# Output products of the last four row tiles cut in two parts, dense products in halves of 64 columns, and x tiles loaded first

### Which function is being tuned?

```python
xn = layernorm(x)                                  # x: (8, 2048, 1024) f32
q, k, v = split(xn @ w_qkv)                        # 16 heads of 64
q, k = rope(q), rope(k)                            # heads with pi bit only
s = q @ k.T / 8 - e * |i - j| / xi + causal        # decay in heads with e bit
attn = softmax(s) @ v @ w_o
gate = softmax(xn @ gate_w.T)                      # 8 experts of rank 16
ffn = xn @ weight.T + (1/16) * sum_e gate_e * lora_V_e @ (lora_U_e @ xn)
y = x + attn * silu(ffn)
```

### What does the change do?

- Every dense piece becomes two matmuls of 64 weight columns each, into the two halves of the same bank.
- The output products of row tiles 12 to 15 are two units each: "w" with pairs 0 to 5, whose product with the gate is added onto x in a buffer of its own (the place of xnT), and "o" with pairs 6 and 7. PAIR_PIECES gives 69 pieces for 62 to each pair of the last chunk. The last additions of tiles 12 to 14 are GpSimd's.
- The last unload of psO goes: Ln reads the denominators, and the last normalization the numerators, from their banks. The other unloads signal each bank by itself, and TensorE waits for each bank by itself.
- The decay row is loaded as two rows of 1 KB in a cleared tile, for a full one of 128 rows; the first weights are issued as x tiles land; the tables are made after the first eviction, and their broadcast after the transposes.

```diff
     c["c_iota"] = iota.astype(np.float32)
-    row = np.zeros((128, CW), dtype=np.float64)
-    row[0] = row[64] = 8.0 * (CW - 1 - np.arange(CW))
+    row = 8.0 * (CW - 1 - np.arange(CW, dtype=np.float64)).reshape(1, CW)
     c["c_row"] = row.astype(ml_dtypes.bfloat16)
...
     for j in range(12, NT):
+        yield "w", j, 0
+        yield "w", j, 1
+    for j in range(12, NT):
         yield "o", j, 0
...
-PIECES = {"q": 8, "k": 8, "v": 8, "g": 2, "f": 9, "o": 8}
+PIECES = {"q": 8, "k": 8, "v": 8, "g": 2, "f": 9, "o": 8, "w": 6}
 UNIT_AT = {u: n for n, u in enumerate(all_units())}
-UNIT_END = list(np.cumsum([PIECES[u[0]] for u in all_units()]))
+UNIT_END = list(np.cumsum([2 if u[0] == "o" and u[1] >= 12 else PIECES[u[0]] for u in all_units()]))
 PROLOGUE = 8 * 8
...
 NSTEP = 320
-PAIR_PIECES = (40, 24, 25, 62)
+PAIR_PIECES = (40, 24, 25, 69)
 FIRST = (10, 6, 6, 10)
...
+    def part_buf(j):
+        lo = 2048 * (j - 12)
+        return xnT[:, lo:lo + 2048].bitcast(F32)
+
     def v_weights(t, p, k):
...
     def tensor_program(tensor):
-        tensor.wait_ge(v_const, 1)
-        tensor.wait_ge(a_invxi, 1)
-        tensor.matmul(psF[:, 512:528], ones1[:], invxi[:], start=True, stop=True).then_inc(pe_bc, 1)
         tensor.wait_ge(p_ident, 1)
...
             tr.then_inc(pe_xt, 1)
+        tensor.wait_ge(v_const, 1)
+        tensor.wait_ge(a_invxi, 1)
+        tensor.matmul(psO[:, 512:528], ones1[:], invxi[:], start=True, stop=True).then_inc(pe_bc, 1)
+
+        def halves(out, weights, moving, start, stop):
+
+            tensor.matmul(out[0:64, :], weights[:, 0:64], moving, start=start, stop=stop)
+            return tensor.matmul(out[64:128, :], weights[:, 64:128], moving, start=start, stop=stop)
...
                 out = psF[:, 512 * (n % 2):512 * (n % 2) + 512]
-                if n == 1:
-                    tensor.wait_ge(v_tab, 1)
                 if n >= 2:
...
                         lo = (k // 2) * 4096 + (2048 if kind == "k" else 0) + dt2 * 256 + 128 * (k % 2)
-                        mm = tensor.matmul(out, wqk[:, lo:lo + 128],
-                                           xnT[:, i * 4096 + dt2 * 512:i * 4096 + dt2 * 512 + 512],
-                                           start=(dt2 == 0), stop=(dt2 == DT - 1))
+                        mm = halves(out, wqk[:, lo:lo + 128],
+                                    xnT[:, i * 4096 + dt2 * 512:i * 4096 + dt2 * 512 + 512],
+                                    dt2 == 0, dt2 == DT - 1)
                         if dt2 == DT - 1:
...
                         lo = dt2 * D + 512 * k
-                        tensor.matmul(out, xn_lhs(i, dt2), wff[:, lo:lo + 512],
-                                      start=(dt2 == 0), stop=False)
+                        halves(out, xn_lhs(i, dt2), wff[:, lo:lo + 512], dt2 == 0, False)
                         yield
...
                     tensor.wait_ge(d_tg[i % 2], 16 * (i // 2 + 1))
-                    tensor.matmul(out, tgT[:, (i % 2) * ER:(i % 2) * ER + ER],
-                                  wvl[:, 512 * k:512 * k + 512],
-                                  start=False, stop=True).then_inc(pe_fill, 1)
+                    halves(out, tgT[:, (i % 2) * ER:(i % 2) * ER + ER],
+                           wvl[:, 512 * k:512 * k + 512], False, True).then_inc(pe_fill, 1)
                     yield
...
                         tensor.wait_ge(d_wo, 16)
-                    tensor.wait_ge(v_norm, NPAIR * (i // 4 + 1))
-                    for p in range(NPAIR):
+                    pairs = range(NPAIR)
+                    if i >= 12:
+                        pairs = range(NPAIR - 2) if kind == "w" else range(NPAIR - 2, NPAIR)
+                    tensor.wait_ge(v_norm, NPAIR * (i // 4) + pairs[-1] + 1)
+                    for p in pairs:
                         q = (i // 4) * 4096 + p * 512 + (i % 4) * 128
                         lo = p * D + 512 * k
-                        mm = tensor.matmul(out, QO[:, q:q + 128], wo[:, lo:lo + 512],
-                                           start=(p == 0), stop=(p == NPAIR - 1))
-                        if p == NPAIR - 1:
+                        mm = halves(out, QO[:, q:q + 128], wo[:, lo:lo + 512],
+                                    p == pairs[0], p == pairs[-1])
+                        if p == pairs[-1]:
                             mm.then_inc(pe_fill, 1)
...
                 tensor.wait_ge(a_exp, s + 1)
-            if t == 0 and s > 0:
-                tensor.wait_ge(v_oc, NPAIR * c + p)
             for bank in range(2):
+                if t == 0 and s > 0:
+                    tensor.wait_ge(v_oc, 2 * (NPAIR * c + p) - 1 + bank)
                 for k in range(2):
...
         scalar.dma_start(iota[:], c_iota).then_inc(d_const, 16)
-        scalar.dma_start(posrow[:], c_row).then_inc(d_const, 16)
+        scalar.wait_ge(v_const, 1)
+        for k in range(2):
+            scalar.dma_start(posrow[64 * k:64 * k + 1, :], c_row).then_inc(d_const, 16)
         scalar.dma_start(trig[:], c_trig[:, 0:2 * CW]).then_inc(d_trig, 16)
-        scalar.wait_ge(v_const, 1)
-        scalar.wait_ge(d_const, 48)
-        scalar.activation(invxi[:], invxi[:], AF.Exp, bias=zeroc[0:1, 0:1],
-                          scale=-1.0).then_inc(a_invxi, 1)
         def copy_transposed(i):
...
         copy_transposed(3)
+        scalar.wait_ge(d_const, 64)
+        scalar.activation(invxi[:], invxi[:], AF.Exp, bias=zeroc[0:1, 0:1],
+                          scale=-1.0).then_inc(a_invxi, 1)
         def gate_exp(j):
...
             den = oc[:, 512:1024]
-            scalar.wait_ge(v_oc, m + 1)
-            scalar.activation(den, den, AF.Ln, bias=zeroc[:, 0:1], scale=1.0).then_inc(a_den, 1)
+            if m == NPAIR * NC - 1:
+                scalar.wait_ge(pe_av, NSTEP)
+                scalar.wait_ge(v_norm, m)
+                src = psO[:, 512:1024]
+            else:
+                scalar.wait_ge(v_oc, 2 * m + 2)
+                src = den
+            scalar.activation(den, src, AF.Ln, bias=zeroc[:, 0:1], scale=1.0).then_inc(a_den, 1)
...
         vector.memset(onex[:], 0.0)
+        vector.memset(posrow[:], 0.0)
         vector.memset(ones64[:], 1.0)
...
             vector.wait_ge(pe_bc, 1)
-            vector.tensor_copy(invxib[:], psF[:, 512:528]).then_inc(v_tab, 1)
+            vector.tensor_copy(invxib[:], psO[:, 512:528]).then_inc(v_tab, 1)
             vector.wait_ge(v_tab, 1)
...
                 vector.tensor_copy(ff_buf(i)[:, 512 * k:512 * k + 512], src).then_inc(v_fill, 1)
+            elif i >= 12:
+                u = ff_buf(i)[:, 512 * k:512 * k + 512]
+                part = part_buf(i)[:, 512 * k:512 * k + 512]
+                if kind == "w":
+                    vector.wait_ge(v_ff, 2 * i + k + 1)
+                    vector.tensor_tensor(src, src, u, ALU.mult).then_inc(v_wm, 1)
+                    vector.wait_ge(v_wm, 2 * (i - 12) + k + 1)
+                    vector.wait_ge(d_part[i - 12], 16)
+                    vector.tensor_tensor(part, src, part, ALU.add).then_inc(v_fill, 1)
+                else:
+                    vector.tensor_tensor(u, src, u, ALU.mult).then_inc(v_fill, 1)
+                    if i == NT - 1:
+                        vector.wait_ge(v_fill, n + 1)
+                        vector.tensor_tensor(part, u, part, ALU.add).then_inc(v_out, 1)
             else:
...
                 vector.wait_ge(v_norm, m)
-            vector.tensor_copy(oc[:, 0:512], psO[:, 0:512])
+            vector.tensor_copy(oc[:, 0:512], psO[:, 0:512]).then_inc(v_oc, 1)
             vector.tensor_copy(oc[:, 512:1024], psO[:, 512:1024]).then_inc(v_oc, 1)
...
             vector.wait_ge(a_rec, m + 1)
-            vector.tensor_tensor(QO[:, lo:lo + 512], oc[:, 0:512], oc[:, 512:1024],
+            out = oc[:, 0:512]
+            if m == NPAIR * NC - 1:
+                vector.wait_ge(pe_av, NSTEP)
+                out = psO[:, 0:512]
+            vector.tensor_tensor(QO[:, lo:lo + 512], out, oc[:, 512:1024],
                                  ALU.mult).then_inc(v_norm, 1)
...
         for i in range(4):
-            if i == 1:
-                tables()
             if i < 3:
...
         for n in range(FIRST_UNITS):
+            if n == 1:
+                tables()
             evict(n, *todo[n])
...
                 normalize(NPAIR * c + p - 1)
-            if t == 4 * c + 3:
+            if t == 4 * c + 3 and s < NSTEP - 1:
                 unload(NPAIR * c + p)
-        while handled < NUNIT and todo[handled][0] != "o":
-            evict(handled, *todo[handled])
-            handled += 1
         while finished < handled:
...
-        load_qk(0)
         gpsimd.wait_ge(v_const, 1)
...
                              fill=0.0).then_inc(p_ident, 1)
+        gpsimd.wait_ge(d_x[1], 16)
+        gpsimd.dma_start(wqk[:, 0:2048], w_qk[:, 0:2048]).then_inc(d_wqk[0], 16)
+        gpsimd.wait_ge(d_x[2], 16)
+        gpsimd.dma_start(wqk[:, 2048:4096], w_qk[:, 2048:4096]).then_inc(d_wqk[1], 16)
```

(37 more changed lines are left out.)

### Where does the old version spend its time?

The page is one execution under the profiler, slowest core; times in us unless marked ns, Lnnn a source line. Parts: engine busy times, 40 slices in busy tenths (PEclk is TensorE's granted clock), DMA queues, the critical chain, the costliest instruction groups (busy, mean ns, idle before and its releaser), DMA issues.

```text
span 695.2 us, 11931 instructions; the slowest of 8 cores (689.6 to 695.2 us)
## 1 busy us (share of the span) xinstructions
PE 612.6 (88%) x3645; PEld 197.0 (28%) x3714; DVE 323.7 (47%) x649; ACT 443.1 (64%) x694; POOL 62.2 (9%) x147
## 2 busy tenths in 40 slices
PE   0497988789989899999999999999999999999955
PEld 0232333233222222222222223323322332333312
DVE  2539678674565523243252214434353544535344
ACT  0412432235757667777777789787877978888930
POOL 4000101000110110001010000100000000000100
PEclk9999999999999999999999999999999999999979
DMA  8996502240011000005106001111111111121005
GB/s 199 181 209 116 137 16 47 45 80 28 16 30 18 15 1 1 1 2 82 41 2 124 1 32 33 64 64 65 62 63 64 63 63 64 53 73 64 5 15 167
DMA packets 27390, 41.82 MB, mean 60 GB/s; under 512 B 16706, under 2 KB 16834, under 8 KB 26818
## 3 DMA queue, kind: packets, MB, share of 16 engines
q1 hardware_dynamic: 24880, 29.63, 15.0%
q0 software_dynamic: 2016, 11.03, 9.6%
q10 hardware_dynamic: 434, 0.40, 0.2%
HBM read 40.02 MB, written 8.39 MB: 70 GB/s over the span
## 4 chain that ended last, share of the span: by engine, by line
PE 72%; DVE 11%; issue 8%; ACT 4%; DMA 4%; DVEq 0%; POOL 0%; ACTq 0%; POOLq 0%; SPq 0%
PE psO L496 20%; PE psF L398 12%; PE psS L472 12%; PE psF L430 8%; PE psF L447 7%; PE psF L409 7%; PE psS L477 4%; DMA posrow<-c_row 2%; ACT P L594 2%; DVE oc L757 2%; DVE oc L756 2%; DVE rot L686 1%; DVE rot L691 1%; PE psF L436 1%; DVE VA L665 1%
## 5 line engine op out<-in xcount | busy, mean ns | idle before, releaser
L594 ACT ACTIVATE P<-psS,biast 128x512 bf16<-128x512 f32 (+3 forms) x320 | 179.2, 621 | 36.1 <-PE psS L477 34.8
L598 ACT ACTIVATE P<-psS,biasc 128x1024 bf16<-128x1024 f32 (+3 forms) x160 | 154.8, 980 | 46.7 <-PE psS L472 45.4
L398 PE MATMUL psF<-xnT,wqk 128*128 128x512 bf16 x485 | 133.7, 396 | 9.2 <-issue 3.4
L496 PE MATMUL psO<-P,VA 128*64 128x512 bf16 (+3 forms) x640 | 120.4, 372 | 18.2 <-DVE oc L757 16.1
L472 PE MATMUL psS<-QO,KT 64*128 64x512 bf16 (+3 forms) x640 | 114.6, 355 | 2.6 <-ACT P L598 1.2
L496 PE MATMUL psO<-P,ones 128*64 128x512 bf16 (+3 forms) x640 | 113.3, 349 | 0.0
L836 POOL TENSOR_SCALAR_AFFINE_SELECT P<-P 128x256 bf16<-128x256 bf16 x128 | 54.1, 423 | 578.2 <-ACT P L594 290.1
L496 PEld LDWEIGHTS psO<-P,VA 128*64 128x64 bf16 x640 | 35.6, 106 | 145.7 <-issue 145.0
L447 PE MATMUL psF<-wqk,QO 128*128 128x512 bf16 x244 | 65.7, 392 | 11.2 <-DVE QO L762 8.5
L430 PE MATMUL psF<-wqk,xnT 128*128 128x512 bf16 x239 | 66.2, 381 | 4.7 <-DVE wv L715 2.0
L573 ACT ACTIVATE oc<-oc,zeroc 128x512 f32<-128x512 f32 x32 | 23.1, 721 | 71.1 <-DVE oc L757 71.0
(11 more groups left out here) (75 smaller groups left out, 467.0 us busy)
## 6 DMA issues: line engine op xcount, KB each, us to landing
wv<-x SPq DMA_DIRECT2D x16, 512.0 KB, 3.4
y<-wv SPq DMA_DIRECT2D x32, 256.0 KB, 2.0
QO<-x SPq DMA_DIRECT2D x8, 512.0 KB, 4.7
wqk<-w_qk POOLq DMA_DIRECT2D x8, 512.0 KB, 32.0
KT<-x SPq DMA_DIRECT2D x8, 512.0 KB, 9.6
wv<-w_v POOLq DMA_DIRECT2D x2, 1024.0 KB, 34.8
wqk<-w_ffT POOLq DMA_DIRECT2D x1, 2048.0 KB, 15.5
wqk<-w_o POOLq DMA_DIRECT2D x1, 2048.0 KB, 15.8
```

Source lines behind the costliest of these rows:

```text
L398: mm = tensor.matmul(out, wqk[:, lo:lo + 128], xnT[:, i * 4096 + dt2 * 512:i * 4096 + dt2 * 512 + 512], start=(dt2 == 0), stop=(dt2 == DT ...
L496: mm = tensor.matmul(psO[64 * k:64 * k + 64, 512 * bank + pre:512 * bank + 512], v_weights(t, p, k) if bank == 0 else ones64[:], P[:, lo + ...
L594: ac = scalar.activation(dst[:, k, pre:512], src[:, k, pre:512], AF.Exp, bias=biast[:, b:b + 1], scale=0.125)
L598: scalar.activation(dst[:, :, pre:512], src[:, :, pre:512], AF.Exp, bias=biasc[:, 0:1], scale=0.125).then_inc(a_exp, 1)
```

### How long did it take before?

| what | before |
|---|---|
| measured, median of 3 | 696.74 us |
| profiled execution, its own time | 697.04 us |
| its span, slowest core (all: 689.6 to 695.2) | 695.2 us |
| PE busy over the span | 612.6 us (88%) |
| ACT busy, DVE busy | 443.1 us (64%), 323.7 us (47%) |
| PE busy in 0 to 20, 20 to 40, 40 to 60 us | 0.57, 11.63, 18.11 us |
| PE busy in 200 to 400, 400 to 600, 600 to 660 us | 191.80, 191.86, 58.93 us |
| PE busy in 660 to 680, 680 to 696 us | 11.50, 6.51 us |
| granted clock in 0 to 60, 60 to 100, 100 to 200 us | 1.00, 0.96, 0.95 |
| granted clock in 200 to 660, 660 to 680, 680 to 696 us | 1.00, 0.74, 0.87 |
| 32 dense matmuls of v in a row, from 41.47 us | 6.91 us |
| DVE product of 128x512 in the output products (L720) | 691 ns |

### What was predicted before the run?

TensorE was taken to bound the middle, the wait for x and tables the start, a chain in which TensorE waits the end. 696.7 - 12 + 2 - 4 - 7.5 = 675 us, 8 times in 10 between 662 and 690.

### Did it help?

The edit saved 5.4% of the run time.

The changed kernel takes 658.53 us (median of 4 runs, 658.44 to 658.75) against 696.36 us before (median of 4: the three runs of the section before and one of 695.98), on the same chip: the ratio is 0.9459, 95% interval 0.9443 to 0.9476, that is 37.8 us faster. The forecast was 675 us, in a range of 662 to 690.

What follows compares the result with a forecast made beforehand.

Steps and rivals of the forecast that it cites:

- Halves: Middle, dense pieces: 0.02 us lost on some 1,300 pieces (27 us), 25 us gained in 320 steps: about +2 us.
- The feared slow side: Dense pieces: two half weight loads don't hide in a row, 0.27 us for 0.24: 39 us more, 714 us; slower: 0.09.
- The start: First projection at 20 to 21 us instead of 32.36, x alone on the queues, tables later: 12 us gained.
- A wait for each bank at pair ends: Pair ends: up to 0.24 us of TensorE's wait goes at each of 31 ends: 4 us gained.
- The end: Behind the last attention: 21 us saved, 56 pieces moved into the attention cost 13.4 us: 7.5 us gained.

### Why the prediction came out too slow

The main cause of the measured 37.8 us (658.5 for 696.4) is the halving of the dense matmuls, and the prediction had it as a loss of 2 us. Taken out of the changed kernel it costs 24.0 us (682.5 for 658.5), put alone into the kernel before it brings 25.7 us (670.3 for 696.1). A piece is one dense matmul of 128 weight columns on 512 columns; the V product and the ones product are those of P with V and with ones, in 64-column matmuls, and the score products have a third shape.

- **Halves, said: 25 us gained by one change of shape less in each step, 27 us lost because a halved piece takes 0.24 us in a row where a whole one takes 0.216; measured: 24 to 26 us gained.** This step failed. The gain was sized nearly right. The loss doesn't exist: the 0.24 us had been read between the V product and the ones product, where the V product is the first of its shape. That first one is longer by 0.02 us; in the changed kernel halved pieces follow each other in 0.21 or 0.22 us and start together. Each step saves 0.10 us (four pieces and the V product 1.10 us instead of 1.20). In 320 steps that would be 32 us; a part goes into longer waits, since with the halves alone TensorE waited 4.8 us for ScalarE's exponentials (2.0 before), 17.3 us for the second unload copy, VectorE's copy of the denominators out of PSUM (16.1) and 4.5 us for the copies of k (4.0). With every second piece whole and the others halved the kernel took 762.4 us, slower than with all whole (682.5): the price lies in the change between neighbours, 0.32 and 0.34 us where neighbours of one shape take 0.216. The Trainium skill, page "TensorEngine Tiling (Array Packing)", section Key Properties, says that changing the tiling mode, and not just the tile, drains TensorE, and that different tiles work in parallel; the traces agree with both, with about 0.1 us for a change and both halves started within 10 ns of each other in most pieces, 30 ns behind some waits. What the 0.1 us is made of stays open: at a change the weight load of 0.09 to 0.11 us starts together with its own matmul and not one matmul ahead, so it may be this load, no longer hidden, as well as a wait for the array to empty.
- **The feared slow side, two weight loads for each piece that don't hide, with 39 us lost.** It did not come in rows of one shape: PEld rose from 197.0 to 245.9 us of busy time, and halved pieces in a row still take 0.216 us, as long as whole ones.
- **The start, said: 12 us gained.** Right in kind, too large: on core 5 the first projection began at 21.8 us (31.5 before; 32.4 on the slowest core) and the first V product at 43.2 us (52.3), and with the old start put back the kernel took 666.2 us, so 7.6 us are kept. The four x tiles ran through VectorE as foreseen; the first twelve or so pieces behind them are 0.43 us apart before the distance halves to 0.216 at 27.3 us, at a granted clock of 1.00 in the record of that stretch. The kernel before has a slow stretch there too (its first 31 pieces took 9.11 us, 32 later ones 6.91), so it is no loss of the change. The traces have no row that explains this pace, nor one that says where the rest of the 12 us went.
- **A wait for each bank at pair ends, said: 4 us gained.** Held: with one wait for both, 661.6 us, 3.05 us more.
- **The end, said: 21 us saved behind the attention, 13.4 us paid inside it, 7.5 us net; measured: nothing net.** With the old end the kernel took 658.3 us against 658.5. The path behind the last attention product got shorter by 18.4 us (36.4 to 18.0 on core 5), not 21; some 7.5 us of the old path were waits for x, loaded again, and no run took away these alone. The last chunk paid 18.9 us, not 13.4: 12.9 us of TensorE work and 6.0 us of new idle time, since ScalarE's exponentials came late for the scores (4.7 us of wait for 1.6 with the old end) and so did the gate products' transposes (2.8 for 0.5). The prediction had priced the moved pieces by TensorE alone, in a stretch in which ScalarE was busy 82% of the time (32.80 of the 40 us from 600 to 640 us).

The errors did not all point one way. Start and end were forecast to bring some 12 us more than they did, and this hid nearly half of the error of the halves: with the loss of 27 us alone struck out, the sum would have been 648 us, 10 us too fast.

The end itself, in three parts of its 18.0 us: from the last attention product at 639.0 us the logarithm, the exponential and the normalization took 2.7 us, to 641.7 (said: 2.4); the products and VectorE operations took 10.5 us, to 652.3 (said: 8); from the last addition to the end 4.7 us (said: 2.5). These three of the prediction make 12.9 us, and it went on with 14. In the middle part TensorE, which had waited 2.67 us, had a granted clock of 0.50 from 642 to 645 us (the 1.2 GHz level), with pieces 0.39 to 0.43 us apart, and VectorE waited 3.2 us for it in all. The direct reading of the last denominators from their bank is one of these links and was not tried alone. The timelines of VectorE and of GpSimd in the changed kernel:

```profile
641.02 0.69 DVE L801 TENSOR_TENSOR QO<-psO,oc 128x512 bf16<-128x512 f32 x1 [0.20 <-ACT oc L598]
...
648.84 0.69 DVE L747 TENSOR_TENSOR QO<-psF,QO 128x512 f32<-128x512 f32 x1 [0.74 <-PE psF L393]
649.64 0.95 DVE L750 TENSOR_TENSOR xnT<-QO,xnT 128x512 f32<-128x512 f32 x1
650.51 0.68 DVE L747 TENSOR_TENSOR QO<-psF,QO 128x512 f32<-128x512 f32 x1
651.30 0.96 DVE L750 TENSOR_TENSOR xnT<-QO,xnT 128x512 f32<-128x512 f32 x1
```

```profile
643.87 7.84 POOL L892 TENSOR_TENSOR xnT<-QO,xnT 128x512 f32<-128x512 f32 x6 [6.73 <-DVE QO L747]
```

Undone one at a time the parts are worth 24.0 + 7.6 + 3.05 - 0.3 = 34.4 us of 37.8. The other 3.4 us are not given to a part. Taken by the ratios, each to the runs of the kernel before made beside it, the four are 24.2, 8.4, 3.3 and 0.4 us, 36.3 in all, and each ratio is known to about 1.2 us either way; so the rest may be noise as well as parts that cushion each other, and no run had two of them undone together.

### What carries over to other kernels?

Where matmuls of 64-column tiles alternate with matmuls over the full array, write the full ones as two halves of the same tile shape: here it cost nothing in a row and saved 0.10 us at each meeting with the V product, 24 to 26 us of the 32 us that 320 steps would make; a part of the rest went into waits for other engines. Read the length of a matmul from a long row of the same shape, not from a pair of neighbours next to a change. Work moved from an idle tail into a stretch must be priced against the second busiest engine there too: 12.9 us of TensorE work cost 18.9 us, all that the shorter tail had gained. Undo a rebuilding in its parts, too: the early loads of x may have been worth something without the moved products.

### What did the runs show of the hardware that was not expected?

- Two matmuls of 64 weight columns each that share their moving data start together (within 30 ns) and take the 0.216 us of one full matmul, also in rows of ten and more pieces.
- A change from a full matmul to 64-column tiles costs 0.10 us (0.32 us for 0.216), back again 0.12 us (0.34), from column tiles to the row tiles of the scores and from these to column tiles 0.10 us (0.31). With every second piece whole it made the kernel 103.9 us slower.
- At a change of shape the weight load starts with its own matmul (both at 401.64 us in the kernel before); in a row of one shape it starts one matmul ahead (629.25 for 629.46 us).
- GpSimd's six additions of 128x512 in f32 took 1.26 or 1.27 us each where VectorE added nothing beside them; the last one, which met one of VectorE's own additions with both inputs in SBUF, took 1.71. VectorE's two additions took 0.95 and 0.96 us for 0.69 us of the same form in the kernel with the old end, where GpSimd was idle; on core 0 of the same run they took 1.27 and 0.69, the second with GpSimd done. VectorE's products with one input in PSUM stayed at 0.69 us beside GpSimd. The Trainium skill, page "GPSIMD Engine Reference", section Key points, names contention with VectorE instructions that have two SBUF inputs; the trace agrees, and the one or the other engine was held up by 0.26 to 0.58 us on these two cores.
